# Two heads in each strip of 32 rows, routing steps between maxima and mdiag, and separate normalisation chains in a fused embedding, attention and expert kernel

**Profiler page.** One profiled execution on the slowest core, in us unless ns is written; L12 is line 12 of the kernel. 1 busy time (PEld: TensorE's weight loads), 2 busy tenths in 40 slices (PEclk: granted clock), 3 DMA queues, 4 the chain that ended last, 5 costly groups with the idle time before them and its releaser, 6 DMA issues.

```text
span 456.2 us, 9920 instructions
## 1 busy us (share of the span) xinstructions
PE 414.2 (91%) x4029; PEld 363.0 (80%) x4029; DVE 258.0 (57%) x562; ACT 187.1 (41%) x326; POOL 147.3 (32%) x185
## 2 busy tenths in 40 slices
PE   3988989999899947598999999999999999999993
PEld 2777678887788826487899988998999999999992
DVE  4687866767956775437478523666344444444442
ACT  5333436565566532353773325523232232323220
POOL 4224114343433230035634423323323332423240
PEclk9999999999999987598999999999999999999999
DMA  8640000020210220032130201201212111030101
GB/s 211 189 147 12 14 1 23 3 71 7 70 45 31 70 70 3 1 63 49 63 111 20 43 22 22 83 23 21 43 42 61 42 20 43 22 82 21 42 0 41
DMA packets 12441, 22.26 MB, mean 49 GB/s; under 512 B 1939, under 2 KB 10559, under 8 KB 12268
## 3 DMA queue, kind: packets, MB, share of 16 engines
q1 hardware_dynamic: 12396, 21.63, 17.6%
HBM read 19.09 MB, written 1.93 MB: 46 GB/s over the span
## 4 chain that ended last, share of the span: by engine, by line
PE 80%; DVE 9%; ACT 4%; issue 3%; DMA 2%; POOL 1%; POOLq 0%; SPq 0%; DVEq 0%; ACTq 0%
PE ring L88 11%; PE ring L89 11%; PE ring L90 11%; PE ring L1436 5%; PE proj_a L88 4%; PE proj_a L90 4%; PE proj_a L89 4%; PE trans L88 3%; PE trans L90 3%; PE trans L89 3%; PE psY L1509 2%; PE ring L1356 2%; DVE mx L1035 2%; DMA wproj<-in_W_proj 2%; ACT probs L741 2%
## 5 line engine op out<-in xcount | busy, mean ns | idle before, releaser
L641 POOL TENSOR_TENSOR hf<-sg,wu 128x456 f32<-128x456 f32 x64 | 74.7, 1172 | 155.3 <-DVE wu L1243 114.2
L88 PE MATMUL ring<-x2h,expert_w_hi 128*128 128x456 f32 x256 | 95.3, 372 | 2.2 <-DVE wu L1243 2.2
L89 PE MATMUL ring<-x2h,expert_w_lo 128*128 128x456 f32 x256 | 95.0, 371 | 0.0
L90 PE MATMUL ring<-x2l,expert_w_hi 128*128 128x456 f32 x256 | 94.3, 368 | 0.0
L1243 DVE TENSOR_TENSOR wu<-ring,wb 128x456 f32<-128x456 f32 x64 | 40.1, 632 | 86.5 <-PE ring L90 72.5
L856 ACT ACTIVATE sg<-ring 128x456 f32<-128x456 f32 x64 | 35.3, 552 | 109.0 <-PE ring L90 108.9
L1250 DVE TENSOR_TENSOR hl<-hf,hh 128x456 fp32r<-128x456 f32 x64 | 53.0, 836 | 23.1 <-ACT hh L863 21.9
L88 PEld LDWEIGHTS ring<-x2h,expert_w_hi 128*128 128x128 f32 x256 | 48.4, 189 | 7.5 <-issue 2.5
L90 PEld LDWEIGHTS ring<-x2l,expert_w_hi 128*128 128x128 f32 x256 | 48.4, 189 | 5.0
L89 PEld LDWEIGHTS ring<-x2h,expert_w_lo 128*128 128x128 f32 x256 | 48.5, 189 | 4.5
L863 ACT CAST hh<-hf 128x456 fp32r<-128x456 f32 x64 | 36.2, 572 | 36.4 <-POOL hf L641 36.3
(11 more groups left out here) (236 smaller groups left out, 738.4 us busy)
## 6 DMA issues: line engine op xcount, KB each, us to landing
wb<-routing_rows SPq DMA_DIRECT2D x32, 228.0 KB, 3.1
stage<-in_expert_weights SPq DMA_DIRECT2D x8, 768.0 KB, 4.8
praw<-in_patches SPq DMA_DIRECT2D x5, 324.0 KB
out_tokens<-res SPq DMA_DIRECT2D x4, 384.0 KB
h<-in_txt SPq DMA_DIRECT2D x2, 616.0 KB
raw<-in_attn_weights SPq DMA_DIRECT2D x1, 1024.0 KB, 15.5
wproj<-in_W_proj SPq DMA_DIRECT2D x1, 768.0 KB, 8.1
h<-emb SPq DMA_DIRECT2D x16, 36.0 KB
```

Source lines behind the costliest of these rows:

```text
L88: pe.matmul(out, whi, xhi, start=first, stop=False)
L89: pe.matmul(out, wlo, xhi, start=False, stop=False)
L90: return pe.matmul(out, whi, xlo, start=False, stop=last)
L641: pool.tensor_tensor(hf[m][:, :], sg[m][:, :], wu[m][:, :], ALU.mult).then_inc(hf_ready, 1)
```

**Starting point.**

| what | value |
|---|---|
| time, median of 3 runs | 457.46 us (456.9 to 460.91) |
| the profiled execution: its time, its span | 457.9 us, 456.2 us |
| mean granted clock | 0.976 |
| PE busy over the span | 414.2 us (91%) |
| PE busy, granted clock, 0 to 30 us | 22.05 us, 1.00 |
| 30 to 60 us | 26.11 us, 1.00 |
| 60 to 160 us | 94.2 us of 100, 1.00 |
| 160 to 180 us | 11.39 us, 0.83 |
| 180 to 200 us | 13.51 us, 0.74 |
| 200 to 220 us | 17.82 us, 0.91 |
| scores of image 10 and of image 12 begin at | 119.98 and 137.31 us |
| VectorE's idle time before mdiag, last three images | 1.32, 2.93 and 2.71 us |
| the two exponentials of an image in the chain | 1.75 us |

**Computes.**

```python
h = concatenate([tokenise(x), txt], axis=1)                  # (16, 114, 256)
# attention on layernorm(h)
c_kv = x @ W_dkv.T                                           # latent, 128 wide
q = x @ W_dq.T @ W_uq.T                                      # 16 heads of 16
q_lat = einsum('bqhd,hdl->bhql', q, k_eff)
attn = softmax(where(causal, einsum('bhql,bkl->bhqk', q_lat, c_kv) / sqrt(hs), -inf))
y = einsum('bhql,hld->bqhd', einsum('bhqk,bkl->bhql', attn, c_kv), v_eff)
h = h + y
# experts on layernorm(h)
inh = sigmoid(x @ Wr / temperature); dist = abs(inh - GOLDEN_CENTER)
w = exp(-dist / 0.1) * in_zone(inh)       # or, where it sums to 0, the two largest of exp(-dist / 0.3)
h = h + sum_e(w_e * (silu(x @ Wg_e) * (x @ Wu_e)) @ Wd_e)
```

**Patch.** Queries and keys are no longer padded. Strip `i` of tile `t` holds two heads of 16 channels, so queries and keys take two tiles each for a pair of images. The queries are copied once by VectorE; the keys are written by ScalarE twice, each copy scaled by a column of ones and zeros (`halves`) that zeroes the other head's rows. The scores then use one query tile as weights and stream both key copies. `cdh` and `cdl` have two buffers, `project_v` is moved to a later pass. The routing pieces of the first four images stand between `maximum` and `maxima_out`, the first two of them one pass earlier; `x2_transposed` of groups 2 and 3 is moved two passes later; the chain of the last third norm runs on GpSimd as `scales(10)`; GpSimd's low parts of the expert weights are written in three pieces; embeddings 1 and pairs 0 and 1 have chains of their own; the embeddings of tiles 4 and 5 are split in two halves on PE.

```diff
-AW = 3 * C + 2 * NB * 128
+AW = 5 * C
 AQ = 3 * C
-AK = AQ + NB * 128
+AK = AQ + C
...
-        qk = [sb(attention, f"qk{b}", [128, 2, NB, TG]) for b in range(2)]
+        cdh = [sb(attention, f"cdh{b}", [128, 2, TG], F32R) for b in range(2)]
+        cdl = [sb(attention, f"cdl{b}", [128, 2, TG], F32R) for b in range(2)]
+        head_keys = [sb(attention, f"head_keys{b}", [128, 2, 2, TG]) for b in range(2)]
+        queries = [sb(attention, f"queries{b}", [128, 2, TG]) for b in range(2)]
...
-        CHAINS = ((1, 3), (3, 6), (Z_COL[2], Z_COL[3]), (Z_COL[3], Z_COL[4] + 1), (H_COL[9], Z_COL[5] + 1),
-                  (0, 4), (H_COL[12], NCOL), (4, 8))
-        THIRD = (5, 7)
+        CHAINS = ((1, 3), (Z_COL[1], Z_COL[1] + 1), (3, 5), (Z_COL[2], Z_COL[3]), (5, 6), (Z_COL[3], Z_COL[4] + 1),
+                  (H_COL[9], Z_COL[5] + 1), (0, 4), (H_COL[12], NCOL), (4, 8), (8, NI))
+        PATCH = (0, 2, 4)
+        THIRD = (7, 9, 10)
+        PIECES = 3
...
# GpSimd
             def weights_low(e):
                 pool.wait_ge(wh_ready, e + 1)
-                pool.tensor_tensor(expert_cols(wl, e), stage[:, :], expert_cols(wh, e).bitcast(F32),
-                                   ALU.subtract).then_inc(wl_ready, 1)
+                for i in range(PIECES):
+                    part = slice(i * EW // PIECES, (i + 1) * EW // PIECES)
+                    pool.tensor_tensor(expert_cols(wl, e)[:, part], stage[:, part], expert_cols(wh, e)[:, part].bitcast(F32),
+                                       ALU.subtract).then_inc(wl_ready, 1)
...
# ScalarE
-            def qk_out(g, s):
-                act.wait_ge(qk_ps, 4 * g + s + 1)
+            def keys_out(g):
+                act.wait_ge(qk_ps, 2 * g + 2)
                 after(act, st_ps, 2 * g - 2)
-                act.copy(qk_tiles(g, s), two_tiles(qk_bank(s))).then_inc(qk_act, 1)
+                for a in range(2):
+                    act.activation(head_keys[g % 2][:, a, :, :], two_tiles(qk_bank(1)), ACT.Identity,
+                                   scale=halves[:, a:a + 1]).then_inc(keys_ready, 1)
...
-                if n == 11:
-                    inhibition_exp(0)
+                if n == 10:
+                    distance_exps(0)
                 if n == 12:
-                    distance_exps(0)
+                    act.wait_ge(scales_ready, 10)
+                    x2_norm(2)
+                if n == 14:
+                    weights_transposed(0)
+                    x2_norm(3)
+            x2_high(3)
             weighted_out(NI - 1)
...
# VectorE, in pass n, after maximum(n + 1)
+                if n == 10:
+                    distances(0)
+                if n == 11:
+                    in_zone(0)
+                if n == 12:
+                    largest(0, 8)
+                if n == 13:
+                    largest(0, 9)
+                if n == 14:
+                    combined(0)
                 if n + 1 < NI:
                     maxima_out(n + 1)
                 divide(n - 1)
...
-                if n == 11:
-                    distances(0)
                 if n == 12:
-                    in_zone(0)
-                    largest(0, 8)
-                if n == 13:
-                    largest(0, 9)
+                    dve.wait_ge(scales_ready, 10)
+                    x2_norm(2)
                 if n == 14:
-                    combined(0)
+                    x2_norm(3)
+            x2_low(3)
             divide(NI - 1)
...
-                    third_norm(8, 8)
+                    third_aggregates(8, 8)
+                    seeds(10)
...
# TensorE
             def project_qk(g, s):
...
                 for k in range(2):
-                    at = (AQ, AK)[which] + (2 * (s % 2) + k) * 128
+                    at = (AQ, AK)[s] + k * 128
                     last = three_pass(pe, qk_bank(s)[:, k * TG:(k + 1) * TG], attw_h[:, at:at + 128], attw_l[:, at:at + 128],
-                                      cdh[:, 1 - which, :], cdl[:, 1 - which, :], True, True)
+                                      cdh[g % 2][:, 1 - s, :], cdl[g % 2][:, 1 - s, :], True, True)
...
                 triangles(causal)
-                for j in range(NB):
+                for t in range(2):
                     for i in range(NB):
-                        last = score_part(n, i, j, True)
+                        last = pe.matmul(bank(i)[0:T, 2 * t * T:2 * (t + 1) * T].rearrange("p (a k) -> p a k", a=2),
+                                         queries_of(n, i, t), keys_of(n, i, t), start=False, stop=(t == 1), skip_group_check=True)
...
                 for j in range(NB):
                     for i in range(NB):
-                        last = score_part(n, i, j, False)
+                        last = pe.matmul(bank(i)[0:T, j * T:(j + 1) * T], keys_of(n, i, j // 2)[:, j % 2, :],
+                                         queries_of(n, i, j // 2), start=False, stop=(j == NB - 1), skip_group_check=True)
...
                     if p < G:
-                        project_qk(p, 2)
-                        project_qk(p, 3)
-                        project_v(p)
+                        project_qk(p, 0)
+                        project_qk(p, 1)
...
                 if n % 2 == 1:
-                    p = (n + 3) // 2
+                    p = (n + 1) // 2
                     if p < G:
-                        project_qk(p, 0)
-                        project_qk(p, 1)
-                    if n in (7, 11, 13):
-                        x2_transposed((0, 2, 3)[(7, 11, 13).index(n)])
+                        project_v(p)
+                    if n in (7, 13):
+                        x2_transposed(0 if n == 7 else 2)
```

More of the change, by code:

```diff
@@ L184, in build @@
         column = sb(upto_attention, "column", [128, 2 * PT + 6])
+        halves = sb(upto_attention, "halves", [128, 2])
         keys = sb(upto_attention, "keys", [128, T], F32R)
@@ L274, in build @@
         qk_ps = sem("qk_ps")
-        qk_act = sem("qk_act")
-        qk_dve = sem("qk_dve")
+        keys_ready = sem("keys_ready")
+        queries_ready = sem("queries_ready")
         v_ps = sem("v_ps")
@@ L338, in veff, with by_strips, in_order @@
             return w[:, 2 * C:3 * C]
-        def strips(w, at):
-            return w[:, at:at + NB * 128].rearrange("p (h x) -> p h x", x=STRIP)[:, :, 0:HS]
+        def by_strips(w, at, a):
+            return w[:, at:at + C].rearrange("p (t i a d) -> p t i a d", t=2, i=NB, a=2)[:, :, :, a, :]
+        def in_order(x, a):
+            return x.rearrange("p (t a i d) -> p t a i d", t=2, a=2, i=NB)[:, :, a, :, :]
         def by_head(x):
@@ L478, in stage_load @@
             def stage_load(e):
-                after(sp, wl_ready, e)
+                after(sp, wl_ready, PIECES * e)
                 sp.dma_start(stage[:, :].unsqueeze(1), expert_weights[:, e:e + 1, :]).then_inc(stage_in, 16)
@@ L622, in _ @@
                 if n == 5:
-                    scales(5)
+                    scales(7)
                 if n == 6:
-                    scales(6)
+                    scales(8)
                 if n == 9:
-                    scales(7)
+                    scales(9)
                 if n in SPLITS:
@@ L641, in _ @@
                     pool.tensor_tensor(hf[m][:, :], sg[m][:, :], wu[m][:, :], ALU.mult).then_inc(hf_ready, 1)
+                if n == 0:
+                    scales(10)
                 if n in (0, 2, 4):
@@ L661, in embeddings_normalised @@
                 w = width(t)
-                if t < 2:
-                    act.wait_ge(ln2_ready, t + 1)
+                if t == 0:
+                    act.wait_ge(ln2_ready, 1)
                 else:
-                    act.wait_ge(scales_ready, (3, 4, 4, 5)[t - 2])
+                    act.wait_ge(scales_ready, (2, 4, 6, 6, 7)[t - 1])
                 after(act, zg_ready, t - 1)
@@ L687, in _ @@
             act.copy(attw_h[:, 0:2 * C], raw[:, 0:2 * C]).then_inc(attw3_hi, 1)
-            act.wait_ge(pads_set, 2)
-            act.copy(strips(attw_h, AQ), by_head(raw_uqT)).then_inc(attw3_hi, 1)
+            for a in range(2):
+                act.copy(by_strips(attw_h, AQ, a), in_order(raw_uqT, a)).then_inc(attw3_hi, 1)
             act.wait_ge(crow_ps, 1)
@@ L696, in _ @@
             patches_out(3)
+            embeddings_normalised(1)
             act.wait_ge(kv_ps, 1)
-            act.copy(strips(attw_h, AK), by_head(proj_a[:, 0:C])).then_inc(attw_hi, 1)
+            for a in range(2):
+                act.copy(by_strips(attw_h, AK, a), in_order(proj_a[:, 0:C], a)).then_inc(attw_hi, 1)
             act.copy(veff(attw_h), proj_a[:, C:2 * C]).then_inc(attw_hi, 1)
@@ L706, in normalised @@
                 else:
-                    act.wait_ge(scales_ready, (3, 3, 4, 5, 5, 7, 7)[g - 1])
-                for m in range(2):
+                    act.wait_ge(scales_ready, (4, 4, 6, 7, 7, 9, 9)[g - 1])
+                for m in range(1 if g == 0 else 2):
```

(144 more changed lines are left out.)

106 lines of the change are left out of this document (49 added, 57 removed).

**Estimate beforehand.** The prediction took attention from about 60 to 158 us as bound by TensorE, busy 94%, with waits at its end the larger term. It summed 6 + 7 + 3 + 3 + 2 + 1.5 = 22.5 us, so 435 us, 425 to 446.

**Effect.** The kernel now needs 4.8% less time.

| | before | after |
|---|---|---|
| time, median | 457.18 us (4 runs, 456.88 to 460.91) | 436.37 us (4 runs, 433.76 to 437.36) |
| ratio, 95% interval | | 0.9518 (0.9451 to 0.9585) |
| the profiled execution's span | 456.2 us | 435.5 us |
| mean granted clock | 0.976 | 0.985 |
| PE busy over the span | 414.2 us | 402.3 us |

The changed kernel is faster by 20.8 us, 4.8%. Its busy shares in 40 slices of 10.9 us show where: the hole at the end of the attention stage is gone, and the granted clock no longer falls there for long.

A forecast was written before the change was run, and what follows sets the result against it.

The forecast's parts named there:

- The saved projections: Attention stage: 12 of 24 matmuls a pair saved, 8 us over six pairs, less stalls, net 6 us.
- The last images: End of attention: without filler the loop of scores, maxima, transposed scores and exponentials needs about 7.5 us an image, 7 us back.
- The reason given for it: VectorE's order: routing's mask product waits 1.91 us for ScalarE, then takes 3.29 us, all ahead of image 14's maxima.
- The routing weights: End of attention: routing pieces in VectorE's idle gap ahead of mdiag remove TensorE's 4.1 us wait, 3 us counted.
- the clock: Last 40 us of attention: granted clock of 0.83 and 0.74 stretches work by about 5.4 us, 3 counted as recovered.
- The Newton chain on GpSimd: Behind attention: TensorE's 2.2 us wait for wu falls with the chain moved to GpSimd, 2 us counted.
- The first tiles' own chains: First tiles: their own chains were put at 1.5 us gained.
- The way it could have been slower: Pieces outlast the gap before mdiag, images 11 to 15 some 3 us late, clock low, stalls: near 463 us.

**Why the prediction came out, and which of its terms did not.**

The main cause of the 20.8 us is the order of the first routing in the last passes of attention. With that order alone put back the kernel took 449.87 us and not 436.37, so 12 to 13 us hang on it. The halved query and key projections are the second cause: with their matmuls issued twice the kernel took 443.49 us, so 6 to 7 us. The two together make about 19 to 20 of the 20.8 us. Each was taken from the changed kernel alone, so they need not add up exactly: from the maxima of image 13 to the experts the old order cost 12.8 us in the changed kernel, while the change as a whole gained 11.8 us there (28.3 us for 40.1).

- **The saved projections, net 6 us.** The forecast counted 12 matmuls of 0.11 us a pair for six pairs, less 0.3 to 0.5 us a pair for stalls. Doubling them cost 7.1 us over all eight pairs, and 6.6 us between the maxima of images 0 and 13, where six pairs hold 7.9 us of matmuls. Right in size. What went into gaps is 1.3 us there, 0.2 us a pair, and 0.3 us a pair from image 4 to 13 (4.1 of 5.3 us showed): the lower end of what was counted, or below it. The scores, with half the instructions and the same columns, took TensorE as long as before: 16 records of 1.01 us in the changed kernel where 32 records of 1.03 us stood.
- **The last images, 7 us.** The forecast was that without VectorE's detour the loop of maxima, transposed scores and exponentials needs 7.5 us an image. Images 13 to 15 took 22.3 us before and 14.8 after: 7.5 us gained, 7.4 us an image.
- **The reason given for it.** The forecast named the mask product of the routing that waits for ScalarE and then takes 3.29 us. The runs split that. With GpSimd's long subtraction moved out of its way the mask product took 0.19 us and the stretch fell from 23.5 to 19.6 us: the 3.29 us were VectorE blocked by GpSimd, not work. The other 4.8 us are the old order itself. With the new passes but the old place behind `divide`, where the next maxima wait for the pieces, the stretch took 17.5 us, so 2.7 of them are the place. The remaining 2.1 come with the old passes; how they divide between the wait for the exponentials (1.6 us in front of the product) and the two pieces in one pass no run shows. The Trainium skill, "SBUF — State Buffer", Who interferes with whom, says that a VectorE instruction with two SBUF inputs contends with a GpSimd instruction that reads SBUF, and that a `tensor_reduce` on trn2 never contends. By that rule the traces agree: the product ran 3.29 us beside a GpSimd operation of 3.45, and the reduction in the middle of the clash took 0.19.
- **The routing weights, 3 of 4.1 us, and the clock, 3 us.** The wait for rt fell from 4.1 to 0.5 us, and with the pieces behind divide it was 4.2 again; right, and it was the place in the idle gap that did it. The clock term is not isolated by any run. From image 13 to the first gate matmul TensorE was idle for 15.1 us before and 5.2 after, and busy for 25.0 and 23.1 us, so 9.9 of the 11.8 us gained there are waits and 1.9 are shorter work. The work grew, though: 4 more x2 transposes and 32 more matmuls of the weighted values fell into the stretch, 1.7 us at the changed kernel's rates. An estimate of what the clock gave is therefore 1.9 + 1.7 = 3.6 us, near the 3 of the forecast, while net of the added work 1.9 us are left. The granted clock of the stretch was 0.79 before and 0.94 after. It did not come back whole in the profiled execution, 0.87 between image 15 and the experts (0.71 before); with the chain on VectorE the same 490 matmuls ran at 1.00 and were busy for 21.5 us. The three terms made 13 us in the forecast and 11.8 in the two traces.
- **The Newton chain on GpSimd, 2 us.** This step, the move of the last layer norm's chain of small dependent operations from VectorE to GpSimd, failed. The 2.2 us wait for wu went as forecast, but the expert stage is only 0.7 us shorter, less than the 1.1 us by which kernels with the same code in it differ, and with the chain back on VectorE the kernel took 435.0 us, no more than the changed one. GpSimd now does the chain and then 3.8 us of low parts before it comes to the products hf, and TensorE waits 2.6 us for their low part hl, where it waited 2.2 us for wu and 0.9 us for hl. The forecast took the removed wait as the gain and did not ask what stood in GpSimd's queue.
- **The first tiles' own chains, 1.5 us.** Not shown, and no run put them back alone. The maxima of image 0 began at 46.3 us before and 46.2 after, while kernels with the changed start began them anywhere from 43.0 to 46.5 us. TensorE's wait for the patch weights to arrive from memory was 2.4 us in the changed kernel's profiled execution and 0.2 us in the one that began at 43.0, so part of the difference is in the loads.
- **The way it could have been slower.** The feared case was pieces longer than the gap ahead of mdiag, taken as 2.7 to 2.9 us, though in one of the last three images it was 1.32. They nearly fill it and in some passes fill it whole, yet TensorE's wait for the maxima never passed 1.5 us in the changed kernel, 0.5 us from 140 us on. One product in a piece took 1.30 us beside GpSimd's subtraction and delayed nothing that could be seen.
- **What the forecast did not have.** Cutting GpSimd's subtraction in three saves about 1.2 us where one VectorE operation stands alone in front of mdiag: the norm of the first x2 group took 3.26 us with one piece and 1.06 with three. It gave nothing beside a row of dependent operations, where one stall of 3.29 us became three of 1.13, 0.94 and 1.25 us.

By the sum: 22.5 us forecast, 20.8 measured, 20.7 between the two profiled spans. Before image 13 the forecast had 7.5 us and the traces have 8.3; from there to the experts 13 and 11.8; behind it 2 and 0.7. The saved projections account for 6.6 of the 8.3. What makes the rest is not shown; the cut of the low parts, some 1.2 us, would be a part of it. That the total came so near owes something to luck, as the missed 2 us for the chain on GpSimd are partly made up by this rest.

**What to carry to other kernels.**

Small dependent steps on a busy engine belong into the gap where it waits for the others anyway, and their inputs should be made a pass earlier. Here the same work cost 5.4 us more behind `divide`, and some 13 us more when it was also a pass late, of which some 4 were the clash with GpSimd. When a tiny operation shows microseconds of busy time, look at what GpSimd did in the same stretch before counting it as work. And before a chain is moved to another engine, read what stands behind it in that engine's queue: here the wait changed its name and kept its size.

**What the hardware showed that was not expected.**

- A VectorE operation on 32 columns that costs 0.19 us alone lasted 3.29 us beside GpSimd's 3.45 us subtraction. The profile books this as busy time, not as a wait. When GpSimd's work is cut in three, a product, a small scalar operation and a copy in one row take 1.13, 0.94 and 1.25 us in place of 0.19, 0.17 and 0.17 unhindered, so the sum stays.
- Cutting one GpSimd subtraction of 1536 columns in three of 512 made it 3.8 us in place of 3.5.
- The granted clock fell in some executions and not in others over the same work. Between the maxima of image 15 and the experts the changed kernel had 0.87 and took 13.6 us; with only the chain moved back to VectorE, which comes later, it had 1.00 and took 12.6. Earlier in the attention stage the image after the maxima of image 8 took 8.7 us in that second kernel at a granted clock of 0.80, and 7.65 us in the first at 1.00.
- The start up to the first maxima took 43.0 to 46.5 us in single executions of kernels with the changed start, more than the effect that one of the change's parts was to have there.
